# A three-stage layer on eight cores: tile halves a column apart, one fold unit per column, spread own-tile stages, residuals by 1 MB loads

## Chip, cores and metric

One Trainium2 chip, the same program on 8 cores, bf16 matmuls with f32 accumulation. The time is device microseconds of the slowest core for one execution, the median of the runs shown. No data passes between cores.

## What is computed

x is 2 sequences of 4096 tokens, 2048 wide. Three residual steps:

```
x = x + 0.5 * ffn(layernorm(x))
x = x + attention(layernorm(x))
x = x + 0.5 * ffn(layernorm(x))

ffn:  h = relu(x @ W1 + b1);  alpha = softmax(h @ W2 + b2)      # K = 8 experts
      vx = einsum('krd,bsd->bskr', V, x)                        # rank R = 64
      out = einsum('bsk,kdr,bskr->bsd', alpha, U, vx)
attention:  Q = x @ Wq.T (16 heads of 128);  latent_k, latent_v = x @ Wk.T, x @ Wv.T   # 64 wide
      q_latent = Q * q_to_latent;  logits = q_latent . latent_k / 8, causal,
      + 0.5 * the same logits within a band of 64;  ctx = softmax(logits) @ (latent_v * v_up)
      out = ctx @ Wo.T
```

## The kernel before

A core takes one of the two sequences and every fourth tile of 128 tokens of it: 8 own tiles. Keys and values need all 32 tiles, so each core runs the first ffn for all of them, in 8 blocks of 4 tiles (512 tokens), the last tile of each block being its own.

**One written order.** `phase1_order` and `phase2_order` give a list of tokens (stage, a, b, part), `ORDER`. TensorE, VectorE, ScalarE, GpSimd and SyncE each walk this list and emit only their own share of each token, with waits on counters. What comes first in the list comes first on every engine, and an engine that waits at a token holds all that stands behind it. `place_banks` deals out the PSUM banks: w0, w1 for W1; m0, m1, m2 for the fills (two of them while scores run, five after the last score); the one bank `ps_x` for T, KT, X2, ZT.

**The first ffn.** A block b has 16 columns of W1 (`W1`, L525, 16 matmuls of 512 columns; relu on ScalarE, L1184). Between the columns stand `U` of the block before (L632, residual and statistics on VectorE, L940, L945), the entry of the next block's tiles, the own tile of the block before and the folds. `tile_entry(b, t)` has four stages, one per column: statistics of both halves and the aggregate (`B1` L842, `R1` L850, on ScalarE L1160 to L1167), then `XN` (normalize a half, 128x1024, ScalarE L1175, into one of two buffers xn) and `XP` (8 transposes L651, copy L864). For the own tile of block b-1: `FZ` (aggregate L958; Ln and Exp L1196, L1199; kvs and nb L962, L964; the key and value tokens to L992), `XH` (normalize a half, L1206), `X2` (transposes into ps_x, L651, copy x2th L1219, store), `KT` (keys transposed, L642). After column 15 come `V` (L582, L587), Z, ZT, SP (softmax over experts and scaling).

**Folds.** Wq with q_to_latent and Wo with v_up are multiplied together on the chip in 32 + 32 units (`FQ` L691, `FO` L704). GpSimd loads a unit's weights (256 KB, L1264) into one of two buffers as soon as the unit two before it is done; VectorE copies the result (L1015, into mix) and SyncE stores it.

**The attention.** 576 steps `S` (scores L761, exp on ScalarE L1243), and three steps behind each its `CV` (L794). `spread` deals a list of fill tokens evenly over the steps of a query tile: `A`, `QS` (bounds of the softmax), `Q`, `CT`, `WO` (L819, residual L1131 into x1buf, statistics), `F3`, `XH` (VectorE L1046), `X3` (transposes L651, copy L1141), and the second ffn of own tiles 0 to 3 (a = 8). After the last step come CT, WO, X3 of tile 7 and the ffn of own tiles 4 to 7 (a = 9) with nothing beside it. The residuals of U and WO come by 256 KB loads into a ring of three (`xa`, L1325), each issued after the addition three before it; the outputs go through `yb`, L1359.

## Time and profile before

| | us |
|---|---|
| median of 3 runs (1593.67 to 1596.71) | 1593.77 |
| the profiled execution | 1587.46 |
| its span, slowest core (4) | 1585.9 |
| spans of the eight cores | 1560.2 to 1585.9 |
| TensorE matmul busy | 1400.5 (88%) |
| VectorE, ScalarE, GpSimd busy | 637.8, 555.0, 84.2 |
| mean granted TensorE clock, core 4 | 0.948 of full |

Busy time includes matmuls at the lower clock. Times in the trace are us from the start of the span. A wait is put down to the engine or transfer that came last. In core 4 the first block's W1 starts at 34.4, the scores at 964.6, the last CV ends at 1442.9, W1 of a = 9 runs from 1464.7 to 1522.7.

### The profile page before, as it was taken

To read this page: it belongs to the slowest core of one execution; us is meant where nothing else is said; L and a number is where in the kernel's file an instruction comes from. 1 tells how busy PE (TensorE), PEld (TensorE's weight loads), DVE (VectorE), ACT (ScalarE), POOL (GpSimd) and SP (SyncE) were. 2 spreads that over 40 slices of the span, in tenths; PEclk is the share of its full clock that TensorE was granted. 3 is DMA by queue.
4 is the path that set the end of the run, shared out by engine and by line. 5 is a ranking of instruction groups with operands and counts; after the bars stand their busy time and mean duration, and the time that the engine had idled before them with its cause. 6 is when DMAs were issued, how large, how long until landed. Compare 5 with 4: busy or idle time off the path is not lost.

```text
span 1585.9 us, 28813 instructions; the slowest of 8 cores (1560.2 to 1585.9 us)
## 1 busy us (share of the span) xinstructions
PE 1400.5 (88%) x9835; PEld 723.1 (46%) x9835; DVE 637.8 (40%) x1173; ACT 555.0 (35%) x1013; POOL 84.2 (5%) x107
## 2 busy tenths in 40 slices
PE   3968999889989989989999988888899998996993
PEld 2435545445444444444454434544455555553441
DVE  4212444544635635626434276345422313334022
ACT  3321131231221222222401104666567676872100
POOL 4000000000000100100000002000000000000000
PEclk9989999999999999999999999999899999997996
DMA  9996552783774863846747262032222111643417
GB/s 195 182 186 125 116 147 64 152 197 79 166 169 90 174 149 98 198 117 174 238 87 177 76 141 79 2 127 88 74 88 68 55 41 55 175 107 93 134 50 168
DMA packets 80651, 194.27 MB, mean 122 GB/s; under 512 B 8832, under 2 KB 17408, under 8 KB 78208
## 3 DMA queue, kind: packets, MB, share of 16 engines
q1 hardware_dynamic: 66976, 159.79, 36.0%
q0 software_dynamic: 13536, 32.64, 14.3%
q8 instruction: 86, 1.41, 0.4%
q14 instruction: 53, 0.43, 0.1%
...
## 4 chain that ended last, share of the span: by engine, by line
PE 72%; DMA 11%; DVE 9%; issue 5%; ACT 2%; SPq 1%; DVEq 0%; ACTq 0%; POOL 0%; POOLq 0%
PE ps_w L525 22%; PE ps_m L582 7%; PE ps_m L632 6%; PE ps_m L540 5%; PE ps_w L761 5%; PE ps_m L819 4%; PE ps_m L719 3%; PE ps_m L761 2%; PE ps_m L651 2%; DMA mix<-wq 2%; DVE st L842 2%; DMA xa<-x_d 2%; PE ps_x L794 2%; PE ps_kv L794 2%; PE ps_kv L587 2%
## 5 line engine op out<-in xcount | busy, mean ns | idle before, releaser
L525 PE MATMUL ps_w<-xh,w1s 128*128 128x512 bf16 x2048 | 477.4, 388 | 0.0
L525 PEld LDWEIGHTS ps_w<-xh,w1s 128*128 128x128 bf16 x2048 | 198.6, 100 | 236.1 <-issue 26.5
L1184 ACT ACTIVATE hb<-ps_w,cf_sb 128x512 bf16<-128x512 f32 x135 | 92.3, 684 | 441.3 <-PE ps_w L525 298.6
L632 PE MATMUL ps_m<-uw,sT 128*128 128x512 bf16 x620 | 157.1, 387 | 11.6 <-DVE w1s L952 8.5
L761 PE MATMUL ps_w<-w1s,kt_sb 65*128 65x512 bf16 x384 | 148.4, 397 | 8.4 <-ACT q2l_sb L1243 5.3
L582 PE MATMUL ps_m<-vw,xh 128*128 128x512 bf16 x512 | 146.5, 388 | 0.0
L1243 ACT ACTIVATE vupt_sb<-ps_w 128x512 bf16<-128x512 f32 x192 | 111.5, 598 | 49.0 <-PE ps_kv L794 22.1
L1243 ACT ACTIVATE q2l_sb<-ps_w 128x512 bf16<-128x512 f32 x192 | 111.2, 597 | 44.8 <-PE ps_x L794 18.4
L940 DVE SCALAR_TENSOR_TENSOR xa<-ps_m,sg,xa 128x512 f32<-128x512 f32 x96 | 71.5, 745 | 118.0 <-PE ps_m L632 116.1
L651 PE MATMUL ps_m<-cb_sb,xn 128*128 128x128 bf16 x640 | 56.3, 239 | 69.9 <-ACT xn L1175 37.7
L587 PE MATMUL ps_kv<-wkv_sb,xh 128*128 128x128 bf16 x512 | 113.7, 222 | 0.0
L540 PE MATMUL ps_m<-xh,w1s 128*128 128x512 bf16 x400 | 99.6, 384 | 0.0
L632 PEld LDWEIGHTS ps_m<-uw,sT 128*128 128x128 bf16 x620 | 56.9, 99 | 77.7 <-issue 23.0
L761 PE MATMUL ps_m<-w1s,kt_sb 65*128 65x512 bf16 x192 | 76.3, 397 | 11.5 <-ACT q2l_sb L1243 10.6
L651 PEld LDWEIGHTS ps_m<-cb_sb,xn 128*128 128x128 bf16 x640 | 46.2, 107 | 87.3 <-issue 75.3
L864 DVE COPY xh<-ps_m 128x1024 bf16<-128x1024 bf16 x64 | 43.5, 682 | 96.7 <-PE ps_m L651 96.7
L842 DVE BATCH_NORM_STATS2 st<-xsb 128x6 f32<-128x512 f32 x116 | 71.7, 678 | 23.3 <-DMA xsb<-xt 23.3
L582 PEld LDWEIGHTS ps_m<-vw,xh 128*128 128x128 bf16 x512 | 51.7, 101 | 63.0 <-issue 7.7
L819 PE MATMUL ps_m<-w1s,xh 128*128 128x512 bf16 x240 | 68.3, 413 | 7.2 <-DMA w1s<-wop_d 6.1
L1175 ACT ACTIVATE xn<-xsb,nb,rr 128x1024 bf16<-128x1024 f32 x58 | 71.2, 1229 | 0.2 <-PE ps_m L651 0.2
L945 DVE BATCH_NORM_STATS2 st<-xa 128x6 f32<-128x512 f32 x96 | 66.6, 694 | 9.9
L1243 ACT ACTIVATE vupt_sb<-ps_m 128x512 bf16<-128x512 f32 x96 | 57.4, 598 | 23.7 <-PE ps_x L794 14.0
...
## 6 DMA issues: line engine op xcount, KB each, us to landing
xa<-xt SPq DMA_DIRECT2D x128, 256.0 KB, 5.3
xsb<-xt SPq DMA_DIRECT2D x58, 512.0 KB, 8.8
x_d<-x1buf SPq DMA_DIRECT2D x16, 1024.0 KB, 7.2
w1s<-w_d SPq DMA_DIRECT2D x32, 512.0 KB, 3.4
xa<-x_d SPq DMA_DIRECT2D x64, 256.0 KB, 4.4
w1s<-w POOLq DMA_DIRECT2D x16, 512.0 KB, 35.3
mix<-wq POOLq DMA_DIRECT2D x32, 256.0 KB, 7.0
mix<-wop POOLq DMA_DIRECT2D x32, 256.0 KB, 6.4
```

What stands on the lines that cost most here:

```text
L525: mm = t.matmul(pw[:, :], w1s[:, 2048 * b + 128 * k:2048 * b + 128 * k + 128], xh[a % 2][:, 512 * k:512 * k + 512], start=(k == 0), stop=( ...
L540: mm = t.matmul(pw[:, :], w1r[i % 4][:, 128 * k:128 * k + 128], x3t[:, k, :], start=(k == 0), stop=(k == 15))
L582: mm = t.matmul(pv[:, :], lhs, vw[:, 512 * k:512 * k + 512], start=(k == 0), stop=(k == 15))
L587: t.matmul(ps_kv[:, 128 * b:128 * b + 128], lhs, wkv[:, 128 * k:128 * k + 128], start=(b == 0 and k == 0), stop=False, skip_group_check=True)
L632: mm = t.matmul(pu[:, :], sl[:, 128 * c:128 * c + 128], uw[:, 2048 * c + 512 * nn: 2048 * c + 512 * nn + 512], start=(c == 0), stop=(c == 3))
L651: mm = t.transpose(pt[:, 128 * c:128 * c + 128], xn[(n - 1) % 2][:, 128 * c: 128 * c + 128], ident)
L761: mm = t.matmul(pw[:, :], kt_sb[:, 128 * i:128 * i + 128], qat[j % 2][:, 512 * hg:512 * hg + 512], start=True, stop=not extra)
L819: mm = t.matmul(bank_of(key)[:, :], cvt[a % 4][:, 128 * c:128 * c + 128], wb[:, 2048 * c + 512 * b: 2048 * c + 512 * b + 512], start=(c == ...
L842: op = v.bn_stats(st1[:, 12 * b + 6 * h:12 * b + 6 * h + 6], buf[:, 512 * h:512 * h + 512])
L940: v.scalar_tensor_tensor(dst, bank_of(key)[:, :], sg[a % 3][:, g:g + 1], xa[i % 3][:, :], ALU.mult, ALU.add).then_inc(S['x1'], 1)
L1184: s.activation(hb[b % 4][:, :], pw[:, :], AF.Relu, bias=b1[:, b:b + 1]).then_inc(S['relu'], 1)
L1243: s.activation(probs[a % 4], bank_of(key)[:, :], AF.Exp).then_inc(S['ex'], 1)
```

## The change

- `tile_entry`: XP of a tile's first half moves one stage later, next to that of the second half.
- `phase1_order`: FZ and XH of the own tile come ahead of the column's entry stages (B1, R1). The second XH moves to column 15, the second X2 behind V's first tile (`back_half`). Fold units: one per column from column 2, in blocks 2 to 6, instead of 16 a block in blocks 2 to 5.
- `phase2_order`: F3 and both XH stand together (`own_parts`), X3's two parts later; Q(7) moves ahead of CT(1), WO(0) ahead of CT(2); U(8) starts at the end of query tile 6, and its last seven units stand behind the last score.
- Buffers: a second x1 buffer for odd own tiles (`x1b`), in place of the query buffers; yb has two slots, in `wkv`.
- Residuals of a = 9: four 1 MB loads (`x9`) issued behind WO(7)'s store, in place of sixteen 256 KB loads; the additions are in place and stored from there. W1 of a second-ffn block waits for the last X3 half at part 2 instead of part 0.

```diff
@@ -32,26 +32,29 @@
-    return [('V', a, 0, 0), ('Z', a, 3, 0), ('V', a, 1, 0), ('ZT', a, 0, 0),
-            ('V', a, 2, 0), ('SP', a, 0, 0), ('SP', a, 1, 0), ('V', a, 3, 0)]
+    own = [('X2', a - 1, 1, 0)] if a > 0 else []
+    return ([('V', a, 0, 0)] + own
+            + [('Z', a, 3, 0), ('V', a, 1, 0), ('ZT', a, 0, 0),
+               ('V', a, 2, 0), ('SP', a, 0, 0), ('SP', a, 1, 0),
+               ('V', a, 3, 0)])
...
             [('XN', b, 2 * t, 0)],
-            [('XP', b, 2 * t, 0), ('XN', b, 2 * t + 1, 0)],
-            [('XP', b, 2 * t + 1, 0)]]
+            [('XN', b, 2 * t + 1, 0)],
+            [('XP', b, 2 * t, 0), ('XP', b, 2 * t + 1, 0)]]
...
     for t in range(4):
-        o += first[t][1] + first[t][2][1:]
+        o += first[t][1] + first[t][2]
         if t < 2:
             o += first[t + 2][0]
-        o += first[t][2][:1] + first[t][3]
+        o += first[t][3]
     for b in range(NB):
@@ -80,29 +83,24 @@
                     o.append(('U', b - 1, u, 0))
+            if b > 0 and m == (13 if late else 12):
+                o += [('FZ', b - 1, 0, 0), ('XH', b - 1, 0, 0)]
             o += at.get(m, [])
             if b > 0:
-                if m == (13 if late else 12):
-                    o += [('FZ', b - 1, 0, 0), ('XH', b - 1, 0, 0)]
                 if m == (14 if late else 13):
                     o.append(('X2', b - 1, 0, 0))
-                if m == 14:
-                    if not late:
-                        o.append(('KT', b - 1, 0, 0))
+                if m == (15 if late else 14):
+                    o.append(('KT', b - 1, 0, 0))
+                if m == 15:
                     o.append(('XH', b - 1, 1, 0))
-                elif m == 15:
-                    if late:
-                        o.append(('KT', b - 1, 0, 0))
-                    o.append(('X2', b - 1, 1, 0))
             if b == 1 and m == 0:
...
                 o += [('WU', 0, 0, 2 * m - 2), ('WU', 0, 0, 2 * m - 1)]
-            if 2 <= b <= 5 and m >= 2:
-                for f in range(16 * (m - 2) // 14, 16 * (m - 1) // 14):
-                    f += 16 * (b % 2)
-                    o.append(('FQ', f // 2, f % 2, 0) if b < 4 else
-                             ('FO', f // 4, f % 4, 0))
+            f = 14 * (b - 2) + m - 2
+            if b >= 2 and m >= 2 and f < 64:
+                o.append(('FQ', f // 2, f % 2, 0) if f < 32 else
+                         ('FO', (f - 32) // 4, f % 4, 0))
         o += back_half(b)
@@ -112,13 +110,15 @@
 def wo_parts(j):
-    return ([('WO', j, n, p) for n in range(4) for p in range(2)]
-            + [('F3', j, 0, 0)])
+    return [('WO', j, n, p) for n in range(4) for p in range(2)]
+
+
+def own_parts(j):
+    return [('F3', j, 0, 0), ('XH', 8 + j, 0, 0), ('XH', 8 + j, 1, 0)]
...
 def x3_parts(j):
-    return [('XH', 8 + j, 0, 0), ('X3', j, 0, 0),
-            ('XH', 8 + j, 1, 0), ('X3', j, 1, 0)]
+    return [('X3', j, 0, 0), ('X3', j, 1, 0)]
@@ -203,25 +203,30 @@
-    w9 = w1_parts(9, 0, 16)
+    u8 = u_parts(8)
     o += spread(0, prep(1) + q_parts(5) + qt(1))
     o += spread(1, prep(2) + q_parts(6)[:4] + ct(0) + q_parts(6)[4:] + qt(2))
-    o += spread(2, prep(3) + ct(1) + q_parts(7) + qt(3))
-    o += spread(3, prep(4) + ct(2) + wo_parts(0) + x3_parts(0) + wo_parts(1)
-                + qt(4) + x3_parts(1))
-    o += spread(4, prep(5) + ct(3) + wo_parts(2) + x3_parts(2) + wo_parts(3)
-                + qt(5) + x3_parts(3) + w1_parts(8, 0, 4))
+    o += spread(2, prep(3) + q_parts(7) + ct(1) + qt(3))
+    o += spread(3, prep(4) + wo_parts(0) + ct(2) + own_parts(0)
+                + wo_parts(1)[:4] + x3_parts(0) + wo_parts(1)[4:] + qt(4)
+                + own_parts(1))
+    o += spread(4, prep(5) + wo_parts(2)[:2] + ct(3) + x3_parts(1)
+                + wo_parts(2)[2:] + own_parts(2) + wo_parts(3)[:4]
+                + x3_parts(2) + wo_parts(3)[4:] + own_parts(3) + qt(5)
+                + x3_parts(3) + w1_parts(8, 0, 4))
     o += spread(5, prep(6) + w1_parts(8, 4, 6) + ct(4) + w1_parts(8, 6, 12)
...
                 + w1_parts(8, 14, 16) + v_parts(8) + qt(7) + wo_parts(4)
-                + x3_parts(4))
-    o += spread(7, u_parts(8)[:4] + ct(6) + u_parts(8)[4:] + wo_parts(5)
-                + x3_parts(5) + wo_parts(6) + x3_parts(6))
+                + own_parts(4) + u8[:2])
+    o += spread(7, u8[2:5] + ct(6) + x3_parts(4) + wo_parts(5) + own_parts(5)
+                + u8[5:8] + x3_parts(5) + wo_parts(6) + own_parts(6)
+                + u8[8:11] + x3_parts(6))
     for n in range(576 - LAG, 576):
         o.append(('CV', n, 0, 0))
-    o += [('CE', 7, 3, 0)] + ct(7) + wo_parts(7) + x3_parts(7)
-    o += w9 + v_parts(9) + u_parts(9)
+    o += [('CE', 7, 3, 0)] + u8[11:14] + ct(7) + u8[14:15] + wo_parts(7)
+    o += own_parts(7) + u8[15:] + x3_parts(7)
+    o += w1_parts(9, 0, 16) + v_parts(9) + u_parts(9)
     return o
@@ -446,16 +454,9 @@
                  vupt[:, 512:1024]]
-        yb = [w1s[:, 2048 * 12 + 1024 * i:2048 * 12 + 1024 * i + 1024].bitcast(
-            F32) for i in range(8)]
-
-        def y_slot(n):
-
-
-            if n < 16:
-                return n % 4, n // 4
-            return n % 8, (n - 16) // 8 + (4 if n % 8 < 4 else 0)
-
+        x1b = [x1buf, w1s[:, 2048 * 12:2048 * 14].bitcast(F32)]
+        yb = [wkv[:, 1024 * i:1024 * i + 1024].bitcast(F32) for i in range(2)]
+        x9 = [w1s[:, 4096 * i:4096 * i + 4096].bitcast(F32) for i in range(4)]
@@ -534,8 +535,8 @@
                         t.wait_ge(R['wrl'][i % 4], 16 * (i // 4 + 1))
-                        if b == 0:
-                            t.wait_ge(S['x3e'], 8 * (a - 8) + 8)
+                    if b == 0 and p in (0, 2):
+                        t.wait_ge(S['x3e'], 8 * (a - 8) + 7 + p // 2)
                     for k in range(4 * p, 4 * p + 4):
@@ -926,9 +927,10 @@
                     n = N_U[key]
-                    i = N_XA[key] - 1
+                    i = N_XA.get(key, 0) - 1
                     v.wait_ge(S['u'], n)
-                    v.wait_ge(R['xal'][i % 3], 16 * (i // 3 + 1))
+                    if a <= 8:
+                        v.wait_ge(R['xal'][i % 3], 16 * (i // 3 + 1))
                     if a < NB:
@@ -944,13 +946,19 @@
                                    dst).then_inc(S['b2'], 1)
+                    elif a == 8:
+                        y = n - 129
+                        if y >= 2:
+                            v.wait_ge(R['yst'][y % 2], 16 * (y // 2))
+                        v.tensor_tensor(yb[y % 2], bank_of(key)[:, :],
+                                        xa[i % 3][:, :],
+                                        ALU.add).then_inc(S['x1'], 1)
                     else:
-                        y = n - 129
-                        sl, had = y_slot(y)
-                        if had > 0:
-                            v.wait_ge(R['yst'][sl], 16 * had)
-                        v.tensor_tensor(yb[sl], bank_of(key)[:, :],
-                                        xa[i % 3][:, :],
+                        g, nn = b // 4, b % 4
+                        if nn == 0:
+                            v.wait_ge(R['x2r'][g], 16)
+                        dst = x9[g][:, 512 * nn:512 * nn + 512]
+                        v.tensor_tensor(dst, bank_of(key)[:, :], dst,
                                         ALU.add).then_inc(S['x1'], 1)
@@ -1044,7 +1052,7 @@
                     v.tensor_scalar(xn[(n - 1) % 2][:, :],
-                                    x1buf[:, 1024 * b:1024 * b + 1024],
+                                    x1b[a % 2][:, 1024 * b:1024 * b + 1024],
                                     r2[:, 3:4], nb[:, 0:1], ALU.mult,
@@ -1121,13 +1129,13 @@
                     v.wait_ge(R['xal'][i % 3], 16 * (i // 3 + 1))
-                    if b == 0:
-                        v.wait_ge(S['xh2'], N_XN[('XH', 7 + a, 1)])
-                        if a == 0:
-                            v.wait_ge(S['x1st'], 128)
-                        else:
-                            v.wait_ge(S['x2st'], 16 * a)
-                    dst = x1buf[:, 512 * b:512 * b + 512]
+                    if b == 0 and a == 0:
+                        v.wait_ge(S['xh2'], N_XN[('XH', 7, 1)])
+                        v.wait_ge(S['x1st'], 128)
+                    if b == 0 and a >= 2:
+                        v.wait_ge(S['xh2'], N_XN[('XH', 6 + a, 1)])
+                        v.wait_ge(R['x2s'][a % 2], 16 * (a // 2))
+                    dst = x1b[a % 2][:, 512 * b:512 * b + 512]
                     v.tensor_tensor(dst, bank_of(key)[:, :], xa[i % 3][:, :],
@@ -1320,7 +1328,7 @@
                     j = 4 * (a - 8) + b // 4
-                    y.wait_ge(S['x2st'], 16 * (j + 1))
+                    y.wait_ge(R['x2s'][j % 2], 16 * (j // 2 + 1))
                     src = x2_d[j][:, 512 * (b % 4):512 * (b % 4) + 512]
@@ -1350,19 +1358,24 @@
                 elif st == 'U':
-                    i = N_XA[key]
+                    n = N_U[key] - 129
                     if a < NB:
...
                     else:
-                        n = N_U[key] - 129
                         y.wait_ge(S['x1'], N_U[key])
+                        dst = yout[n // 4][:, 512 * (b % 4):
+                                           512 * (b % 4) + 512]
+                    if a == 8:
+                        y.dma_start(out=dst, in_=yb[n % 2]).then_inc(
+                            R['yst'][n % 2], 16)
+                    if a == 9:
                         y.dma_start(
-                            out=yout[n // 4][
-                                :, 512 * (b % 4):512 * (b % 4) + 512],
-                            in_=yb[y_slot(n)[0]]).then_inc(
-                                R['yst'][y_slot(n)[0]], 16)
-                    if i + 2 < len(XA_LIST):
-                        load_xa(i + 2)
+                            out=dst,
+                            in_=x9[b // 4][:, 512 * (b % 4):
+                                           512 * (b % 4) + 512]
+                            ).then_inc(S['y9'], 16)
+                    elif N_XA[key] + 2 < len(XA_LIST):
+                        load_xa(N_XA[key] + 2)
                 elif st == 'FZ':
@@ -1419,10 +1432,16 @@
                     if b == 3:
-                        y.dma_start(out=x2_d[a], in_=x1buf[:, :]).then_inc(
-                            S['x2st'], 16)
-            for i in range(8):
-                y.wait_ge(R['yst'][i], 96 if i < 4 else 32)
+                        y.dma_start(out=x2_d[a], in_=x1b[a % 2][:, :]).then_inc(
+                            R['x2s'][a % 2], 16)
+                    if b == 3 and a == 7:
+                        for i in range(4):
+                            y.wait_ge(R['x2s'][i % 2], 48 + 16 * (i // 2))
+                            y.dma_start(out=x9[i], in_=x2_d[4 + i]).then_inc(
+                                R['x2r'][i], 16)
+            for i in range(2):
+                y.wait_ge(R['yst'][i], 128)
+            y.wait_ge(S['y9'], 256)
     return nc
```

The instruction order at three places. ScalarE in block 3, behind the relu of column 12; before, with L1184 the relu, L1160 to L1167 R1, L1196 to L1206 FZ and XH of the own tile, L1175 XN, L1219 the copy x2th:

```order
L1160 ACTIVATE tmp<-mv,cf_sb 128x1
L1163 ACTIVATE rr<-tmp 128x1
L1165 ACTIVATE sg<-tmp 128x1
L1167 ACTIVATE hr<-tmp,cf_sb 128x1
L1196 ACTIVATE tmp<-mv,cf_sb 128x4
L1199 ACTIVATE r<-tmp 128x4
L1206 ACTIVATE xn<-x1buf,nb,r 128x1024
L1184 ACTIVATE hb<-ps_w,cf_sb 128x512
L1175 ACTIVATE xn<-xsb,nb,rr 128x1024
L1219 ACTIVATE x2th<-ps_x 128x1024
L1184 ACTIVATE hb<-ps_w,cf_sb 128x512
L1175 ACTIVATE xn<-xsb,nb,rr 128x1024
```

and now (L1192 relu, L1204 to L1214 FZ and XH, L1168 to L1175 R1, L1183 XN, L1227 x2th):

```order
L1204 ACTIVATE tmp<-mv,cf_sb 128x4
L1207 ACTIVATE r<-tmp 128x4
L1214 ACTIVATE xn<-x1buf,nb,r 128x1024
L1168 ACTIVATE tmp<-mv,cf_sb 128x1
L1171 ACTIVATE rr<-tmp 128x1
L1173 ACTIVATE sg<-tmp 128x1
L1175 ACTIVATE hr<-tmp,cf_sb 128x1
L1192 ACTIVATE hb<-ps_w,cf_sb 128x512
L1183 ACTIVATE xn<-xsb,nb,rr 128x1024
L1227 ACTIVATE x2th<-ps_x 128x1024
L1192 ACTIVATE hb<-ps_w,cf_sb 128x512
L1183 ACTIVATE xn<-xsb,nb,rr 128x1024
```

FZ and XH moved ahead of R1; R1 now stands between them and the next relu, and x2th still follows that relu and XN.

TensorE at the end of block 3, before (L525 column of W1, L651 transposes of xn, L691 fold unit, L642 KT, L582 the first of V):

```order
L525 MATMUL ps_w<-xh,w1s 128x512 x16
L651 MATMUL ps_m<-cb_sb,xn 128x128 x8
L642 MATMUL ps_x<-cb_sb,ktok 64x128 x4
L691 MATMUL ps_m<-q2l_sb,mix 128x64 x8
L525 MATMUL ps_w<-xh,w1s 128x512 x16
L651 MATMUL ps_m<-cb_sb,xn 128x128 x8
L651 MATMUL ps_x<-cb_sb,xn 128x128 x8
L691 MATMUL ps_m<-q2l_sb,mix 128x64 x16
L582 MATMUL ps_m<-vw,xh 128x512
```

and now (L526, L652, L692, L643, L583):

```order
L526 MATMUL ps_w<-xh,w1s 128x512 x16
L643 MATMUL ps_x<-cb_sb,ktok 64x128 x4
L692 MATMUL ps_m<-q2l_sb,mix 128x64 x8
L526 MATMUL ps_w<-xh,w1s 128x512 x16
L652 MATMUL ps_m<-cb_sb,xn 128x128 x16
L692 MATMUL ps_m<-q2l_sb,mix 128x64 x8
L583 MATMUL ps_m<-vw,xh 128x512
```

One fold unit instead of two ahead of V, both next-tile transposes behind column 15, and the own tile's second ones no longer ahead of V.

SyncE's transfers from WO(7) to the end, before (L1325 residual loads, L1422 store of x2, L1329 W1 columns, L1359 outputs):

```order
L1325 DMA xa<-x_d 128x512 x4
L1422 DMA x_d<-x1buf 128x2048
L1329 DMA w1s<-w_d 128x2048 x12
L1359 DMA yout<-w1s 128x512
L1325 DMA xa<-x_d 128x512
L1359 DMA yout<-w1s 128x512
```

and now (L1333, L1435, L1440 the 1 MB loads, L1369 outputs of U(8), L1337 W1 columns, L1372 outputs of U(9)):

```order
L1333 DMA xa<-x_d 128x512 x5
L1435 DMA x_d<-w1s 128x2048
L1440 DMA w1s<-x_d 128x2048 x4
L1369 DMA yout<-wkv_sb 128x512 x3
L1337 DMA w1s<-w_d 128x2048 x12
L1372 DMA yout<-w1s 128x512 x16
```

The four 1 MB loads and three outputs of U(8) now stand between the store of x2 and the W1 columns, and no load stands among the last outputs.

## Rows read from the trace of the kernel before

**Rows 1.** The page, part 1: busy us, share of the span, instructions.

```profile
PE 1400.5 (88%) x9835; PEld 723.1 (46%) x9835; DVE 637.8 (40%) x1173; ACT 555.0 (35%) x1013; POOL 84.2 (5%) x107
```

**Rows 2.** Waits of TensorE: line waited for, us in total, times, longest.

```profile
PE ps_m L651 <- DVE xn L1046: 28.9, 14, 4.2
PE ps_m L691 <- DMA mix<-wq: 15.5, 7, 3.5
PE ps_x L651 <- ACT xn L1206: 12.7, 6, 2.3
...
PE ps_m L704 <- DMA mix<-wop: 8.0, 4, 3.3
```

**Rows 3.** Sums over stretches at half clock: five behind folds, six behind X3.

```profile
sum 23.80, PE 19.34 PEld 9.20 DVE 9.85 ACT 2.47 POOL 3.05; mean PE 3.87 PEld 1.84 DVE 1.97 ACT 0.49 POOL 0.61
...
sum 36.10, PE 33.11 PEld 18.73 DVE 10.18 ACT 14.64 POOL 0.00; mean PE 5.52 PEld 3.12 DVE 1.70 ACT 2.44 POOL 0.00
```

**Rows 4.** Timeline of TensorE, column 8 of block 2: start, us [idle before].

```profile
303.15 0.39 PE L691 MATMUL ps_m<-q2l_sb,mix 128*128 128x64 bf16 x8 [2.80 <-DMA mix<-wq]
305.67 0.58 PE L691 MATMUL ps_m<-q2l_sb,mix 128*128 128x64 bf16 x8 [2.13 <-DMA mix<-wq]
```

**Rows 5.** Timeline, columns 12 to 14 of block 3.

```profile
440.92 2.46 DVE L842 BATCH_NORM_STATS2 st<-xsb 128x6 f32<-128x512 f32 x4
...
442.08 0.69 ACT L1184 ACTIVATE hb<-ps_w,cf_sb 128x512 bf16<-128x512 f32 x1 [5.46 <-PE ps_z L554]
...
446.14 0.16 DVE L962 TENSOR_TENSOR kvs<-r,sg 128x4 f32<-128x4 f32 x1 [0.79 <-ACT r L1199]
...
447.84 0.42 DVE L992 TENSOR_REDUCE kn<-ksq 128x4 f32<-128x256 bf16 x1
...
448.02 0.61 PE L651 MATMUL ps_x<-cb_sb,xn 128*128 128x128 bf16 x8 [2.25 <-ACT xn L1206]
...
449.37 1.01 ACT L1219 ACTIVATE x2th<-ps_x 128x1024 bf16<-128x1024 bf16 x1
...
452.69 0.41 PE L642 MATMUL ps_x<-cb_sb,ktok 128*64 128x128 bf16 x4
```

**Rows 6.** The page, part 5: normalization of a half on ScalarE.

```profile
L1175 ACT ACTIVATE xn<-xsb,nb,rr 128x1024 bf16<-128x1024 f32 x58 | 71.2, 1229 | 0.2 <-PE ps_m L651 0.2
```

**Rows 7.** Timeline from the last CV to the first W1 of a = 9.

```profile
1442.60 0.30 PE L794 MATMUL ps_kv<-vtok,vupt_sb 128*128 128x65 bf16 x2
...
1455.83 0.69 DVE L1131 TENSOR_TENSOR x1buf<-ps_w,xa 128x512 f32<-128x512 f32 x1 [0.24 <-PE ps_w L819]
...
1459.87 1.01 PE L651 MATMUL ps_m<-cb_sb,xn 128*128 128x128 bf16 x8 [4.22 <-DVE xn L1046]
...
1462.75 1.01 PE L651 MATMUL ps_m<-cb_sb,xn 128*128 128x128 bf16 x8 [1.87 <-DVE xn L1046]
...
1464.70 0.58 PE L540 MATMUL ps_w<-xh,w1s 128*128 128x512 bf16 x1 [0.94 <-DVE xh L1141]
```

**Rows 8.** Chain that ended last: start, us, what; at three places.

```profile
173.22 1.73 PE ps_m L632 x8
...
1038.02 0.32 SPq L1413
...
1041.26 12.32 DMA w1s<-wop_d
```

**Rows 9.** DMA issues of 1038 to 1054 and 1060 to 1465: KB each, us to landing.

```profile
w1s<-wop_d SPq DMA_DIRECT2D x8, 512.0 KB, 7.5
...
x_d<-x1buf SPq DMA_DIRECT2D x8, 1024.0 KB, 5.5
...
yout<-w1s SPq DMA_DIRECT2D x16, 256.0 KB, 5.0
```

**Rows 10.** The last 45 us: busy, clock, DMA share, GB/s; VectorE's waits.

```profile
1541.00:1586.00 45.00, 18.11 (x64) 5.96 (x62) 11.04 (x17) 0.00 (x0) 0.00 (x0) 0.68 0.76 169
...
DVE w1s L952 <- DMA xa<-x_d: 26.2, 11, 3.8
```

9 lines of the change are left out of this document (6 added, 3 removed), and 2 rows, old and new, of the table SIGNALS.

## The prediction, made before the changed kernel ran

> **What bounds the kernel.** I read the page first, then who waits for whom on TensorE, then the clock of the stretches behind those waits, then the timeline at three places. All numbers are of core 4, the slowest, in an execution of 1587.46 us, 6.3 us under the median of 1593.77. TensorE is busy for 88% of the span, and no other engine for more than 40% [rows 1]: the time is TensorE's work, plus its waits, plus what the clock takes after them. The reader should see in [rows 2] that the waits belong to few pieces: the transposes of normalized halves (L651) and the fold units (L691, L704). In [rows 3] the granted clock behind them is half, 1.2 instead of 2.4 GHz, in stretches that are full of work; this work would take half as long. The end is another matter: there VectorE's last additions wait for 256 KB loads [rows 10].
>
> **Fold units, one per column.** Columns 8 and 15 of blocks 2 to 5 had two units each. A unit's load goes out when the unit two before it is done, so the second of a pair has little time: [rows 4] show 2.13 us behind a first that had waited 2.80. For such loads TensorE waits 15.5 + 8.0 = 23.5 us [rows 2]. Spread out, each load has two columns, about 10 us. The 2.80 fell on a first unit, and I keep it and one of 0.7, and count the other 20.0. The short waits for VectorE's copies (column 5) come from the statistics ahead of them and stay. The five slow stretches behind fold units hold 19.34 us of work [rows 3], of which half, 9.7, goes. The units' own work only moves; block 6 gets 8 of them and one of the short waits, 0.7. Sum: -20.0 - 9.7 + 0.7 = **-29.0**. If no wait went, it would be 0; if all went, -34.
>
> **Own tile before the statistics.** In blocks 2 to 6 TensorE waits about 2.2 us in column 13 for the own tile's first half (12.7 us in six places [rows 2]), since VectorE does the next tile's statistics, 2.46 us, ahead of FZ [rows 5]. Now FZ and XH come first, and that wait goes: relu ends at 442.77, and Ln and Exp bring kvs to about 443.5, where it was 446.14; XH can end by 445.1, and TensorE wants it at 448.02 - 2.25 = 445.8. But ScalarE now has R1 behind XH and ahead of column 13's relu, and R1 needs the statistics. From kvs: 2.1 us for the rest of FZ (446.14 to 448.26), 2.46 statistics, 0.4 aggregate, 1.0 for R1's activations, and 2.7 for relu, XN and the copy x2th, together 8.7, so 452.2. TensorE comes to KT at 445.8 + 0.4 + 0.2 + 3.45 = 449.8. KT uses the one bank ps_x, which that copy frees, and **waits 2.4 us there**. Before, x2th ended at 450.38, ahead of KT at 452.69. So in these five blocks the wait moves on by a column, and the clock loses as before: 0. The Z and T stages see no change. In block 0 the transposes come a column later, so after a late load TensorE resumes with a W1 column instead of waiting for one normalization more (1229 ns [rows 6]); in block 1, where the statistics stay ahead, XH no longer stands behind XN. I count one such activation each, **-2.4**; the bounds are 0 and -4. The second transposes of the own tile cost 0.4 behind V's first tile, as before.
>
> **Own-tile stages spread in the attention.** XH, transposes, XH, transposes stood back to back, and TensorE waited 28.9 us in 14 places for xn [rows 2]; 4.22 + 1.87 of them are in the tail [rows 7], which leaves 22.8. Now both halves are written together and the transposes stand 8 to 25 steps later, and a second x1 buffer lets the next WO go ahead. These waits go, and with them half of the 33.11 us of work in six slow stretches [rows 3], 16.6. Scores and fills cover them; without this cover the 28.9 would be back. What is late next is a bank, since the fills share two. The scores' waits behind QS stay, as QS and ScalarE's order there don't change, and WO(0)'s wait for its weights, whose loads and use move forward by about as much. Sum: **-39.4**; with half of it given back, -20.
>
> **The tail before W1(9).** Seven units of U(8) move behind the last score. Two units take 1.73 us [rows 8], seven 6.05, which the attention no longer has. U11 must wait until U9 is stored, in a ring of two, and CT's copy stands behind it on VectorE; WO(7) starts some 3 us later than before, while its four additions then wait less. I put the last of them 14.5 us after the last CV, before 13.6 (1442.9 to 1456.52 [rows 7]).
> Then SyncE stores x2 (1 MB), issues three 1 MB loads, **waits for the store to land** (5.5 us [rows 9]), issues the fourth, and only then stores U13. U15's addition waits for that store, and X3's copies, which W1(9) needs, stand behind U15 on VectorE. Ahead of U13's store the queue holds 0.25 + 1 + 4 MB. Eight loads of 512 KB took from 1038.02 to 1053.58, 15.6 us for 4 MB [rows 8]; 5.5 MB take 21.4. The least is a store issued at +7 that lands in 3.3; the largest, at the 169 GB/s of [rows 10], 34 us. I take 21.4, by the nearest row, large pieces behind one another. W1(9) starts 0.5 + 21.4 + 0.7 (U15) + 0.7 (copy) + 0.25 = 23.5 us after the last WO addition, before 8.2 [rows 7], and TensorE has nothing else. Balance: 15.3 + 0.9 - 6.05, and 1 us more of slow clock: **+11.2**.
> The Trainium skill ("DMA: Bandwidth & Descriptors", Bandwidth) gives each core about 358 GB/s when both of an HBM domain stream. As an estimate from that page the queue would take 16 us and the sum be 5 us less. The eight loads moved 4.19 MB in 15.6 us, 269 GB/s, and I go by them.
>
> **The end.** 16 additions, 16 loads and 16 stores of 256 KB took 45 us in one queue [rows 10]. Now the residuals lie in SBUF and 4.19 MB of stores remain. TensorE's 16 units and two transposes put the last addition some 14 us after the first, at 1555, and the end at 1558; stores at 169 GB/s give 1566; I take 1561, nearer the first since the loads go: **-25** (20 to 28).
>
> Sum: -29.0 - 2.4 - 39.4 + 11.2 - 25 = -84.6, and 1593.8 - 84.6 = **1509.2**. The bounds of the small costs make it 1496 to 1522.
>
> **Rivals.**
> - *The store overtakes* (0.15). If the queue doesn't hold U13's store behind 4 MB, W1(9) starts near +12: 1498. For it: a store alone is quick. Against: the last of the eight loads landed 12.32 us after its issue [rows 8], behind the others. The Trainium skill ("DMA: Bandwidth & Descriptors", Queues, rings and completion order) says that completion is not first-in-first-out per issuing engine, though each ring is consumed in order.
> - *KT doesn't wait* (0.10). If R1 ends sooner than I add up, five waits of 2.2 and 5 us of clock go: 1493.
> - *Waits come back in the attention* (0.13). F3 and two XH hold VectorE for 3 us at a stretch, next to QS. If half of the 39.4 returns before scores or banks: 1529. Against: VectorE is 40% busy [rows 1].
> - *Fold loads are late all the same* (0.04), in block 6 beside the stores of W1: 1523.
> - *The ring of two stops the attention* (0.03). Fourteen units of U(8) wait for the store two before. At the median landing of 5.0 us [rows 9], if all of it fell on TensorE, this costs 70; from 6.0 us each it eats the whole gain, and at twice the median it is 140 and 1649, slower. Against: units stand three to five steps apart and a landing runs beside them.
> The instruction order does what the change says, so no rival rests on that.
>
> **Numbers.** The forecast has 0.55, and 1496 to 1522. For 8 in 10 I take in the two faster rivals in part and the returned waits: 1487 to 1532. A measurement of this kernel can tell 0.2%, 3 us, from no change. Faster 0.95, within 0.2% 0.02, slower 0.03, which is the last rival.
>
> **What would show it.** In the new profile: the folds' waits for a DMA down from 23.5 to some 4 us; in blocks 2 to 6 no wait of the first ps_x transposes for xn, but 2 to 2.5 us of KT behind x2th; hardly a wait for VectorE's xn in the attention; a stop of 15 to 18 us before W1(9), with U15 waiting for a store; about 20 us from the first U(9) addition to the end, and no load in it. I am wrong if KT doesn't wait, if W1(9) starts less than 18 us after the last WO addition, or if the attention isn't some 40 us shorter beside the 6 that moved.

## The result and the profile after

| | kernel before | changed kernel |
|---|---|---|
| median (three and four executions), same chip | 1593.77 us (1593.67 to 1596.71) | 1517.11 us (1511.88 to 1522.82) |
| ratio, 95% interval | 1 | 0.956 (0.952 to 0.960) |
| profiled execution | 1587.46 us | 1521.54 us |
| spans of the eight cores | 1560.2 to 1585.9 | 1499.2 to 1519.9 |

Executions in which the cores of one die show a lower granted clock and a longer span, or that lie over 1.5% above the fastest of their kernel, are left out of every median here and below.

Faster by 4.4% by the ratio on record; the two medians alone give 0.952, the lower end of its interval. The forecast was 1509.2 with 1487 to 1532 around it; as a ratio to the 1593.77 shown before it was 0.947, under the interval. The sum said -84.6; the medians differ by 76.7 us, the ratio makes it some 70, and the slowest cores' spans of the two profiled executions differ by 66.0: the change brought 8 to 19 us less than the sum said. Run again beside the last experiments, the changed kernel took 1511.88 us, 0.960 of before (0.954 to 0.965).

TensorE waits of the changed kernel, core 5, the slowest (line, what it waited for: us in total, times, longest):

```profile
PE ps_m L652 <- ACT xn L1183: 22.1, 3, 19.5
PE ps_w L541 <- DVE xh L1149: 19.7, 1, 19.7
PE ps_m L762 <- ACT q2l_sb L1251: 10.6, 5, 3.6
...
PE ps_x L643 <- ACT x2th L1227: 9.0, 5, 2.6
PE ps_w L762 <- ACT q2l_sb L1251: 7.6, 5, 3.6
PE ps_m L820 <- DMA w1s<-wop_d: 6.7, 1, 6.7
...
PE ps_m L705 <- DMA mix<-wop: 4.4, 3, 3.0
PE ps_w L652 <- DVE xn L1054: 3.6, 1, 3.6
...
PE ps_x L652 <- ACT xn L1214: 2.7, 1, 2.7
```

The first row is almost all the start of the program, and the 10.6 and 7.6 are the scores behind QS, which had 10.6 and 5.3 before on core 4. Of [rows 2] the 28.9 us for xn from VectorE are gone but for 3.6 in the tail, the folds' 23.5 for a DMA are 4.4 (8.5 on core 2), and the own tile's 12.7 in six places are 2.7 in one. Two rows are new: KT's 9.0 in five places, and one of 19.7 ahead of W1(9).

Where the time went, by stages: the median over the eight cores of one profiled execution each, worked out from the first and last instruction of a stage on each core (single cores differ by up to 16 us, and the granted clock falls in other places on each). "Blocks" is from block 2's first W1 to block 7's; it lies within the first column.

| kernel | to the first score | blocks | first score to last CV | last CV to W1(9) | W1(9) to the end |
|---|---|---|---|---|---|
| before | 960.3 | 556.0 | 477.7 | 20.0 | 113.6 |
| changed | 933.0 | 532.4 | 439.6 | 39.4 | 93.5 |
| changed, second profile | 930.9 | 529.9 | 439.8 | 39.3 | 93.5 |

On core 4 alone, whose rows the prediction used, the four steps are -30.7, -29.9, +20.8 and -26.2.

The attention of core 7, before and then changed (us, then busy time and instructions of PE, PEld, DVE, ACT and POOL, granted clock, DMA share, GB/s):

```profile
961.70:1436.30 474.60, 426.13 (x4007) 242.01 (x4007) 175.93 (x306) 316.00 (x605) 26.87 (x7) 0.94 0.25 79
```

```profile
926.00:1365.80 439.80, 408.95 (x3980) 235.85 (x3981) 170.16 (x299) 313.05 (x605) 26.87 (x7) 0.97 0.24 77
```

Of the 34.8 us that it lost, 17.2 are busy time (the moved units and the clock, 0.94 to 0.97) and 17.6 waits. Two cores of each profile lack the records of some 65 matmuls in this stage, so that their busy time reads some 5 us too low (cores 0 and 6 before, 2 and 4 changed). In the mean of the other six the stage lost 37.0: 19.1 busy (427.3 to 408.2), 17.9 waits. In the mean of all eight it lost 36.1.

KT in block 3, core 5: first VectorE, then ScalarE, then TensorE (start, duration, in brackets the idle time before and what ended it):

```profile
427.19 0.16 DVE L970 TENSOR_TENSOR kvs<-r,sg 128x4 f32<-128x4 f32 x1 [2.59 <-ACT r L1207]
...
429.22 2.46 DVE L843 BATCH_NORM_STATS2 st<-xsb 128x6 f32<-128x512 f32 x4
...
432.21 0.30 ACT L1168 ACTIVATE tmp<-mv,cf_sb 128x1 f32<-128x1 f32 x1 [3.40 <-DVE mv L851]
...
434.69 1.00 ACT L1227 ACTIVATE x2th<-ps_x 128x1024 bf16<-128x1024 bf16 x1
...
435.83 0.38 PE L643 MATMUL ps_x<-cb_sb,ktok 128*64 128x128 bf16 x4 [1.80 <-ACT x2th L1227]
```

From kvs to the end of x2th 8.50 us pass (427.19 to 435.69); the prediction added up 8.7. The statistics hold R1, R1 holds relu, XN and x2th on ScalarE, and x2th holds the bank that KT wants.

The tail of core 5 (SPq: SyncE's issues; a duration there includes what it waits between them):

```profile
1400.04 0.42 SPq L1435 DMA_DIRECT2D x_d<-w1s  x1
...
1400.56 8.58 SPq L1440 DMA_DIRECT2D w1s<-x_d  x4
...
1403.87 0.68 DVE L953 TENSOR_TENSOR wkv_sb<-ps_m,xa 128x512 f32<-128x512 f32 x1
1409.24 14.85 SPq L1369 DMA_DIRECT2D yout<-wkv_sb  x3
1422.99 0.69 DVE L953 TENSOR_TENSOR wkv_sb<-ps_m,xa 128x512 f32<-128x512 f32 x1 [18.45 <-DMA yout<-wkv_sb]
1423.60 0.68 DVE L1149 COPY xh<-ps_w 128x1024 bf16<-128x1024 bf16 x1
...
1424.42 1.87 PE L541 MATMUL ps_w<-xh,w1s 128*128 128x512 bf16 x4 [19.68 <-DVE xh L1149]
```

U14's addition is at 1403.87, U15's at 1422.99. Between them VectorE has nothing and waits for U13's store, which SyncE issued only at 1409.24, behind the four loads. X3's copies and W1(9) follow U15 at once.

In that stall core 5's queue moved 284 GB/s, core 2's 390 (same columns as the windows above; core 5 first):

```profile
1401.00:1422.00 21.00, 1.87 (x16) 1.63 (x16) 2.89 (x5) 0.28 (x2) 0.00 (x0) 0.54 0.94 284
```

```profile
1400.60:1415.00 14.40, 1.86 (x16) 1.63 (x16) 2.34 (x4) 0.00 (x0) 0.00 (x0) 0.50 1.00 390
```

### The profile page after: what moved, and what is told of

Its sections match the earlier page's. It is cut to its first block, busy times and chain, and to the rows that moved or that the text cites. A ratio compares the mean times of both kernels' runs of the same rounds, so it can differ in the third digit from the quotient of the medians.

```text
span 1519.9 us, 28762 instructions; the slowest of 8 cores (1499.2 to 1519.9 us)
## 1 busy us (share of the span) xinstructions
PE 1375.0 (90%) x9835; PEld 714.4 (47%) x9835; DVE 634.6 (42%) x1173; ACT 551.6 (36%) x1013; POOL 84.2 (6%) x107
## 4 chain that ended last, share of the span: by engine, by line
PE 72%; DMA 10%; DVE 8%; issue 5%; ACT 3%; SPq 1%; DVEq 0%; ACTq 0%; another core or an unknown queue 0%; POOL 0%; POOLq 0%
PE ps_w L526 23%; PE ps_m L583 7%; PE ps_m L633 6%; PE ps_m L541 6%; PE ps_w L762 5%; PE ps_m L820 3%; PE ps_m L720 3%; PE ps_m L762 3%; DMA xsb<-xt 2%; DVE st L843 2%; PE ps_kv L795 2%; PE ps_x L795 2%; PE ps_kv L588 2%; PE ps_w L541 2%; DMA yout<-wkv_sb 2%
## 5 line engine op out<-in xcount | busy, mean ns | idle before, releaser
L526 PE MATMUL ps_w<-xh,w1s 128*128 128x512 bf16 x2048 | 477.5, 388 | 10.6 <-ACT hb L1192 10.6
L526 PEld LDWEIGHTS ps_w<-xh,w1s 128*128 128x128 bf16 x2048 | 198.1, 100 | 248.6 <-issue 39.3
L1192 ACT ACTIVATE hb<-ps_w,cf_sb 128x512 bf16<-128x512 f32 x135 | 92.2, 683 | 449.7 <-PE ps_w L526 276.5
L762 PE MATMUL ps_w<-w1s,kt_sb 65*128 65x512 bf16 x384 | 145.1, 388 | 11.1 <-ACT q2l_sb L1251 7.6
L633 PE MATMUL ps_m<-uw,sT 128*128 128x512 bf16 x596 | 146.1, 379 | 3.6 <-DVE sp L912 2.6
L583 PE MATMUL ps_m<-vw,xh 128*128 128x512 bf16 x512 | 141.7, 379 | 3.3 <-DMA vw<-varr 2.0
L762 PE MATMUL ps_m<-w1s,kt_sb 65*128 65x512 bf16 x192 | 74.7, 389 | 11.8 <-ACT q2l_sb L1251 10.6
L583 PEld LDWEIGHTS ps_m<-vw,xh 128*128 128x128 bf16 x512 | 50.7, 99 | 63.8 <-issue 6.0
L652 PE MATMUL ps_m<-cb_sb,xn 128*128 128x128 bf16 x632 | 49.0, 233 | 27.4 <-ACT xn L1183 22.1
L1183 ACT ACTIVATE xn<-xsb,nb,rr 128x1024 bf16<-128x1024 f32 x58 | 71.2, 1230 | 0.2 <-PE ps_m L652 0.2
L1168 ACT ACTIVATE tmp<-mv,cf_sb 128x1 f32<-128x1 f32 x32 | 9.4, 294 | 155.1 <-DVE mv L851 155.1
```

The lines of the kernel that those rows point to most:

```text
L526: mm = t.matmul(pw[:, :], w1s[:, 2048 * b + 128 * k:2048 * b + 128 * k + 128], xh[a % 2][:, 512 * k:512 * k + 512], start=(k == 0), stop=( ...
L583: mm = t.matmul(pv[:, :], lhs, vw[:, 512 * k:512 * k + 512], start=(k == 0), stop=(k == 15))
L633: mm = t.matmul(pu[:, :], sl[:, 128 * c:128 * c + 128], uw[:, 2048 * c + 512 * nn: 2048 * c + 512 * nn + 512], start=(c == 0), stop=(c == 3))
L762: mm = t.matmul(pw[:, :], kt_sb[:, 128 * i:128 * i + 128], qat[j % 2][:, 512 * hg:512 * hg + 512], start=True, stop=not extra)
L1183: s.activation(xn[(n - 1) % 2][:, :], piece(8 * a + b)[0], AF.Identity, bias=nb1[:, g:g + 1], scale=rr1[:, g:g + 1]).then_inc(S['xh2'], 1)
L1192: s.activation(hb[b % 4][:, :], pw[:, :], AF.Relu, bias=b1[:, b:b + 1]).then_inc(S['relu'], 1)
```

## The experiments

All are edits of the changed kernel. They ran in three groups, each on one chip, beside the kernel before (medians 1582.92, 1580.48 and 1581.94). Since cores and executions differ by the clock, a cause is read from its own stage, as medians over the cores, and the time only tells whether anything else moved. The blocks are counted by TensorE's weight loads, of which no record is missing.

| kernel | median us | ratio to before (95%) | blocks | attention | last CV to W1(9) | W1(9) to the end |
|---|---|---|---|---|---|---|
| x9_in_w1 | 1499.14 | 0.949 (0.945 to 0.953) | 529.2 | 440.1 | 25.8 | 93.5 |
| x9_fourth | 1508.03 | 0.955 (0.951 to 0.959) | 531.2 | 441.7 | 36.1 | 92.7 |
| x3_first | 1503.82 | 0.955 (0.947 to 0.963) | 530.6 | 442.0 | 25.5 | 98.5 |
| kt15 | 1503.69 | 0.952 (0.947 to 0.958) | 520.2 | 440.5 | 39.1 | 93.0 |
| folds_paired | 1558.25 | 0.987 (0.982 to 0.992) | 562.7 | 444.4 | 40.1 | 94.8 |
| own_back | 1514.78 | 0.958 (0.954 to 0.962) | 525.7 | 439.8 | 38.5 | 93.3 |
| att_back | 1550.53 | 0.982 (0.977 to 0.987) | 532.2 | 480.8 | 37.8 | 93.3 |
| xa256 | 1519.62 | 0.965 (0.955 to 0.974) | 530.3 | 440.6 | 25.8 | 112.9 |
| after_again | 1511.88 | 0.960 (0.954 to 0.965) | 529.9 | 439.8 | 39.3 | 93.5 |
| x9_kt15 | 1488.26 | 0.943 (0.939 to 0.948) | 519.1 | 443.0 | 25.4 | 92.8 |
| x9_kt_x3 | 1484.19 | 0.939 (0.936 to 0.942) | 519.8 | 439.4 | 22.7 | 91.3 |
| u8_in | 1498.32 | 0.949 (0.946 to 0.952) | 529.5 | 445.2 | 17.3 | 91.9 |

**The stall before W1(9), first: the loads go later.**

```
     elif st == 'WO' and p == 1:      # the loop over x9[0..3] is removed here
     elif st == 'W1' and a >= NB and p == 3:
+        if a == 9 and b in (2, 4, 6, 8):
+            c = b // 2 - 1
+            y.wait_ge(R['x2s'][c % 2], 48 + 16 * (c // 2))
+            y.dma_start(out=x9[c], in_=x2_d[4 + c]).then_inc(R['x2r'][c], 16)
```

> The four 1 MB loads are issued behind columns 2, 4, 6 and 8 of W1(9); nothing else changes. Theory A (U13's store is held by SyncE's wait and by the 5 MB ahead of it in the queue, and W1(9) stands behind U15 on VectorE): W1(9) starts 9 to 11 us after the last WO addition in place of 24.6, TensorE's 19.4 us wait goes to some 4, and the time falls by 13 to 16 us, to about 1502. Rival B (the stall comes from TensorE's or VectorE's own work there, the units moved behind the last score): W1(9) starts where it did, time unchanged. Rival C (the loads are in time only because they go so early): the stall goes, but the first U(9) addition of each group waits for its load, and the end grows by what the start of W1(9) gains.

W1(9) starts 13.6 us sooner, 9.3 us after the last WO addition in place of 23.1 at the median, and the end stays at 93.5. No addition of a = 9 waits for a load: rival C is out, and so is B. What is left of the wait on core 2, U15's addition:

```profile
1392.27 0.69 DVE L953 TENSOR_TENSOR wkv_sb<-ps_m,xa 128x512 f32<-128x512 f32 x1 [3.70 <-DMA yout<-wkv_sb]
```

**Second: only the fourth load goes later** (the loop runs to three; the fourth stands behind column 2 of W1(9)).

> Only the fourth 1 MB load goes later (behind column 2 of W1(9)), so SyncE no longer waits for the x2 store before it issues U13's store, but 0.25 + 1 + 3 MB are still ahead of that. Theory A1 (the bytes ahead decide, one behind the other at some 250 GB/s): U13's store lands about 4.25 MB x 4 us = 17 us after the last WO addition, W1(9) starts 5 to 6 us sooner than in the changed kernel. Rival A2 (what holds it is SyncE's wait for the x2 store to land, and a store overtakes loads in the queue): it lands 5 us after its issue, and W1(9) starts 13 us sooner, as with all four moved.

Core 2:

```profile
1391.43 0.42 SPq L1439 DMA_DIRECT2D x_d<-w1s  x1
1391.95 2.90 SPq L1444 DMA_DIRECT2D w1s<-x_d  x3
1395.41 12.95 SPq L1369 DMA_DIRECT2D yout<-wkv_sb  x3
```

SyncE now issues U13's store at once, 4.0 us behind that of x2, and no longer waits for a landing. The store lands all the same only at 1407.17, 11.8 us later and 0.67 us behind the third load (1406.50). On the eight cores it lands 14.9 to 18.9 us after x2's store is issued, median 17.4, where theory A1 had 17; in every one the store of x2, the three loads and the store of U13 land in the order of issue. The start of W1(9) comes 3.3 us sooner (3.7 from the last WO addition), less than the 5 to 6 of theory A1 and far from the 13 of rival A2. So it is the bytes ahead; SyncE's wait cost little by itself, since what it held would have stood behind the loads anyway.

**Third: who waits.** The loads stay, the order of the last tokens changes:

```
-    o += own_parts(7) + u8[15:] + x3_parts(7)
+    o += own_parts(7) + x3_parts(7) + u8[15:]
```

> Tile 7's X3 transposes and copies stand ahead of U13, U14 and U15, the loads stay as they are. Theory A (X3's copies only wait since they stand behind U15 on VectorE): the copies are done 3 to 5 us after XH, W1(9) starts 8 to 11 us after the last WO addition, and the time falls by 10 to 15 us; part of the wait may come back at Z's copy in W1(9)'s column 4, if U15 still waits for U13's store. If the queue holds W1(9) in another way (the weights of its columns 4 and on, which are loaded behind the 4 MB), TensorE stops in columns 4 to 6 by 5 us or more and half of the gain or all of it is lost.

W1(9) starts 13.9 us sooner, but its columns take 5.0 us longer. Core 2's waits behind the last CV:

```profile
PE ps_m L541 <- DMA w1s<-w_d: 4.5, 1, 4.5
PE ps_w L652 <- DVE xn L1054: 4.2, 1, 4.2
```

The stall was VectorE's order, U15 ahead of X3's copies; and the same 4 MB then hold up a load of W1's weights for 4.5 us, which costs a third of the gain, where the last sentence of the expectation had half or all of it.

**KT a column later.**

```
-                if m == (15 if late else 14):
-                    o.append(('KT', b - 1, 0, 0))
-                if m == 15:
-                    o.append(('XH', b - 1, 1, 0))
+                if m == 15:
+                    o += [('KT', b - 1, 0, 0), ('XH', b - 1, 1, 0)]
```

> KT goes from column 14 to column 15 in blocks 2 to 6 (where it already is in block 1), ahead of the second XH. Theory (KT waits for ps_x to be freed by x2th's copy, 9.0 us in 5 places, and the clock falls behind each): the five waits go, blocks 2 to 6 get 9 us shorter by the waits and some 5 by the clock, and the time falls by 10 to 14 us. Rival (the wait moves on again, to the second X2 transposes or to ZT, which use the same bank): the sum of ps_x waits stays at 9 and the blocks keep their length.

The five waits are gone from the list, nothing takes their place, and the blocks are 12.2 us shorter than in the first profile of the changed kernel, 9.7 shorter than in the second. The first score comes 12.9 and 10.8 us sooner, within the 10 to 14 of the theory. (The edit moves KT in block 7 too, where the changed kernel had no such wait.) The waits were 9.0 us on core 5 and 9.5 on core 2, which leaves the clock between nothing and 3 us, not the 5 expected: blocks 2 to 6 had only 8.5 and 5.1 us at the lower clock in the two profiles of the changed kernel, and have 3.4 here.

**The folds back in pairs.**

```
-            f = 14 * (b - 2) + m - 2
-            if b >= 2 and m >= 2 and f < 64:
+            if 2 <= b <= 5 and m >= 2:
+                for f in range(16 * (m - 2) // 14, 16 * (m - 1) // 14):
```

> Only the fold units go back: 16 in each of blocks 2 to 5, two in columns 8 and 15. Theory (the second of a pair has no time for its load): the folds' waits for a DMA come back from some 3 us to about 20 us, the granted clock is half behind them, the stretch from block 2 to the first score is 25 to 30 us longer, and the time rises by 25 to 30 us, to about 1543; nothing moves behind the first score. Rival (those waits went with the new order of the own tile, not with the spreading): less than 8 us.

The first score comes at 962.2 instead of 933.0, 29.2 us later. Core 2, the waits of the blocks:

```profile
PE ps_m L693 <- DMA mix<-wq: 16.5, 6, 4.5
PE ps_x L644 <- ACT x2th L1228: 10.0, 5, 2.6
PE ps_m L706 <- DMA mix<-wop: 9.8, 5, 3.7
```

26.3 us of waits for loads are back (4.5 and 4.0 in the changed kernel on that core), and the time at the lower clock ahead of the first score rises from 27.3 to 52.9. The spreading alone is worth its whole term. The time moved by more, 0.987 against 0.956 to 0.960, some 43 to 49 us where 25 to 30 were expected; the profiled execution is the fastest of the four (1548.67), and its stages add up to 36 us more at the median of the cores, 29.2 of them ahead of the first score. What the other three lost beyond that was not profiled.

**The own tile's order back** (FZ and XH behind the entry stages, the second XH at column 14, X2 at 15, XP one stage earlier, as in the kernel before).

> Only the own tile's order in the blocks goes back (FZ and XH behind the statistics, the second XH and X2 in columns 14 and 15, XP of a first half next to XN). Theory (that part only moved five waits of about 2 us from X2 to KT, and is worth one shorter wait in block 0 and one in block 1): the waits of the first ps_x transposes for xn come back with 2.2 us each, KT's waits go, blocks 2 to 6 keep their length within 3 us, and the time changes by 0 to +4. Rival (the part brought its share of the 27 us that the blocks lost): +8 or more.

The waits in the blocks of core 2, changed kernel and then this one:

```profile
PE ps_x L643 <- ACT x2th L1227: 9.5, 5, 2.6
PE ps_m L692 <- DMA mix<-wq: 4.5, 3, 2.2
PE ps_m L705 <- DMA mix<-wop: 4.0, 1, 4.0
PE ps_m L692 <- DVE mix L1023: 2.8, 3, 0.9
PE ps_m L692 <- DVE x1buf L942: 1.7, 2, 1.0
PE ps_m L705 <- DVE x1buf L942: 1.5, 2, 0.8
PE ps_kv L588 <- DVE xh L865: 1.2, 2, 0.6
```

```profile
PE ps_x L653 <- ACT xn L1215: 10.8, 5, 2.3
PE ps_m L693 <- DMA mix<-wq: 3.6, 3, 3.0
PE ps_m L706 <- DMA mix<-wop: 2.8, 3, 1.5
PE ps_m L693 <- DVE mix L1024: 2.2, 3, 0.9
PE ps_m L706 <- DVE mix L1024: 1.5, 2, 0.8
```

The big wait only changed its name, 9.5 for 10.8. But the changed order has small ones that this one lacks: 3.2 us of fold units behind the additions into x1buf, since the unit of column 11 now meets them, and 1.2 of V behind the copy of column 15's transposes. The blocks are 4.2 to 6.7 us shorter without this part of the change (against its second and first profile), blocks 0 and 1 together 0.8 to 2.0 longer. In the whole time the two can't be told apart. Neither theory foresaw the sign.

**The attention's own-tile stages back to back.** After each of WO(0) to WO(6):

```
-    own_parts(j), later x3_parts(j)
+    [('F3', j, 0, 0), ('XH', 8 + j, 0, 0), ('X3', j, 0, 0),
+     ('XH', 8 + j, 1, 0), ('X3', j, 1, 0)]
```

> Only F3, XH, X3, XH, X3 of own tiles 0 to 6 stand back to back again, right behind WO; U(8) stays where the change put it. By the prediction's term the attention gets 39 us longer: 22.8 of waits for xn and 16.6 of half-clock work. By the traces (between first score and last CV 38 us shorter at the median of the cores, 6 of it the moved units) it is 28 to 33 us. If U(8)'s move alone made part of that (fewer fills beside a full ScalarE), it is 20 to 25 us. Nothing changes ahead of the first score or behind the last CV.

The attention takes 480.8 instead of 439.6 us: 41.2. The waits for xn are back with 24.3 us in ten places on core 4, and the time at the lower clock rises from 27.3 to 73.4:

```profile
PE ps_m L655 <- DVE xn L1057: 24.3, 10, 4.1
```

So the spreading is worth at least what its term said, in these surroundings. But 480.8 is also 3.1 us more than the kernel before had, which did the seven units as well.

**The residuals by 256 KB again.** The four 1 MB loads are gone, U(9)'s residuals come through the ring xa, the additions still write into x9.

> Only the residuals of a = 9 come by sixteen 256 KB loads into the ring of three again, each issued two additions ahead; the additions still go into the big buffers and the stores start from there. Theory: the last part (first U(9) to the end) is some 20 to 25 us longer, since 8 MB and a load ahead of each addition go through the queue, and the stall before W1(9) shrinks by 13 to 15 us, since 4 MB no longer stand ahead of U13's store: the time rises by 6 to 11 us. So the 1 MB loads are worth 20 to 25 us, and where they are issued costs 14. Rival (what made the old end slow is the sharing of queue slots through yb, not the loads): the end stays near 20 us and the time falls by about 14.

The end is 19.4 us longer (112.9), the stall 13.6 shorter: +5.8, at the foot of the 6 to 11 that the theory gave. The rival of the shared slots is out. VectorE waits for the loads again:

```profile
DVE w1s L958 <- DMA xa<-x_d: 24.8, 13, 5.4
```

The three executions lie apart (1517.57, 1519.62 and 1536.82), so their median says little; the stages carry the verdict.

**The seven units back into the attention**, on top of x9_in_w1: `u8[8:]` stands in query tile 7, and none behind the last CV.

> On top of x9_in_w1 all sixteen units of U(8) go back into the last query tile; none stands behind the last score. By the prediction's term (seven units cost TensorE 6.05 us wherever they stand) the attention gets 6 us longer and the stretch from the last CV to WO's last product 3 to 5 us shorter, the transposes of tile 7 then wait some 4 us for xn: within 2 us of x9_in_w1. If moving them out had shortened the attention by little (the attention with seven units less lost some 38 and not 45.5 us, and with the own-tile stages back it was 3 us longer than before), it gets only 0 to 3 us longer, and the time falls by 2 to 5 us against x9_in_w1.

The attention gets 5.1 us longer than in x9_in_w1 and the stretch to W1(9) 8.5 shorter. The first part is the 6.05 of the term, all but 1 us: the units cost TensorE their work where they stand, and moving them out did shorten the attention. The second part is more than their work; with nothing of U(8) ahead of CT(7) and WO(7), no store of the ring of two holds VectorE there either. The time is that of x9_in_w1.

**The versions that combine them.**

> The changed kernel as it is, beside the others of this group on one chip, so that differences of 5 us can be told. Every theory: within 5 us of 1517, a ratio of about 0.956, the stages as in its first profile (attention about 440 us at the median of the cores, 25 us from the last WO product to W1(9)).

> The 1 MB loads behind columns of W1(9), and KT in column 15. If the two gains are apart in time and add, W1(9) starts 14 us sooner behind WO and blocks 2 to 6 are 8 us shorter: 20 to 24 us under the changed kernel of this group, ratio about 0.942. If the slower die's clock eats part of it: 12 to 18 us.

> As x9_kt15, and in the tail U13, U14, X3, X3, U15 instead of U13, U14, U15, X3, X3. In x9_in_w1 U15's addition still waited 3.7 us for U13's store and X3's copies behind it. Theory: with the two units ahead as cover and U15 behind, W1(9) starts 3 to 4 us sooner than with x9_kt15. Rival (the transposes wait for xn in its place, 5.4 us in x3_first, where nothing covered them): within 1 us of x9_kt15.

```
-    o += own_parts(7) + u8[15:] + x3_parts(7)
+    o += own_parts(7) + u8[15:17] + x3_parts(7) + u8[17:]
```

The two gains add: x9_kt15 is 23.6 us under the changed kernel of its group, with the blocks 10.8 shorter and W1(9) 13.9 sooner. With U13 and U14 as cover and U15 behind the copies, W1(9) starts 2.7 us sooner still, where 3 to 4 were expected. Core 5:

```profile
1385.87 0.76 PE L650 MATMUL ps_m<-cb_sb,xn 128*128 128x128 bf16 x8 [2.60 <-DVE xn L1052]
...
1387.40 1.91 PE L631 MATMUL ps_m<-uw,sT 128*128 128x512 bf16 x4
1389.10 3.86 PE L539 MATMUL ps_w<-xh,w1s 128*128 128x512 bf16 x16
```

x9_kt_x3 is the fastest: 1484.19 us, 0.939 of before and 27.7 us under the changed kernel of the same group.

## Why the prediction was right and where it was wrong

- **Folds, -29.0.** Right: undone alone, +29.2 at the first score. The waits for a DMA went to 4.4 us on core 5 and 8.5 on core 2, where the term left 3.5, and the clock with them.
- **Own tile before the statistics, -2.4.** The mechanism was right and the sign wrong. KT waits behind x2th in five blocks, 1.8 to 2.6 us in four of core 5 and 0.7 in one, where 2.4 was added up; the path to x2th came out within 0.2 us. Only blocks 0 and 1 gained, 0.8 to 2.0. What the step left out is what else the order moves: folds that now meet the additions, and V behind a copy. By the first score (933.0 and 930.9, and 927.7 without it) the part costs 3 to 5 us.
- **Attention, -39.4, and the moved units, -6.05.** This is the term that was mis-sized. Together -45.5; measured -38.1 at the median of the cores, -36.1 in their mean, -29.9 on core 4. The units are right: u8_in put them back for 5.1, and with each matmul counted up to the start of the next, U's share of the attention fell by 6.0. The waits fell by 17.9, not 22.8: some came back as scores behind exp (15.9 to 18.4 us on core 2), transposes behind the copies that free their bank, and U and T behind the store two before. The step said that a bank would be late next and gave it no price. The busy time other than the units' fell by 13.1, not 16.6 (cores with all their records). Halving was not the fault: on core 4 before, matmuls of 512, 128 and 65 columns follow each other after 216, 56 and 29 ns at full clock and after 427, 107 and some 56 at the lower one, short ones too. These two rows, 2.5 us apart on either side of a fall of the clock (granted 1.00 and 0.50), show it for eight matmuls of 128 columns:

```profile
1344.48 0.61 PE L651 MATMUL ps_m<-cb_sb,xn 128*128 128x128 bf16 x8 [3.54 <-DVE xn L1046]
...
1346.97 1.04 PE L651 MATMUL ps_m<-cb_sb,xn 128*128 128x128 bf16 x8
```

What was mis-sized is the work at the lower clock that goes: the time at that clock fell by 32.8 us (60.6 to 27.9) on the six cores, not 36.1, and the work in it by 30.0 (53.8 to 23.8), not 33.1. Half of that is 15.0; the 1.9 down to 13.1 stay open. On core 4 the lower clock lasted 37.5 us against 27.3 at the median core, which is part of its gap. The step that was off is thus the size of this term, waits and clock alike, and not its mechanism. What I can't settle: att_back, plus the seven units, would be some 8 us longer than the kernel before; its order of WO and CT is not that of before, and its lower clock lasts 13 us longer, but which of the moves does that was not tried. With it, the 41.2 of att_back is not what the spreading brought to the kernel before.
- **The tail, +17.2 to W1(9).** Right in mechanism and nearly in size: +19.4 at the median, +20.8 on core 4. From the last WO addition to W1(9) the median went from 7.9 to 23.1 us, where the sum had 8.2 to 23.5. U15's addition waits for U13's store behind 5.25 MB; dose and order were tested apart. The rival that the store overtakes is out: in x9_fourth SyncE issued it early and it landed behind the loads. The units ahead of CT and WO(7), with their ring of two, held these longer than I had added up: the last WO addition ends 17.6 us after the last CV at the median, where I had 14.5; without them, in u8_in, it is 12.4. The Trainium skill ("DMA: Bandwidth & Descriptors", Queues, rings and completion order) says completion is not first-in-first-out per issuing engine though each ring is consumed in order; here, loads and stores of SyncE's one queue landed in the order of their issue on all eight cores. By the same page's Bandwidth section, about 358 GB/s a core, the prediction had put 16 us beside its 21.4: from x2's store to U13's landing core 5 took 22.9 and core 2 took 17.3, with 284 and 390 GB/s in the rows above, and the median of the eight cores was 21.0. The figure lies between two cores of one chip, and the nearest row of the trace gave the median and the slowest core better.
- **The end, -25.** On core 4 -26.2. At the median of the cores -20.1, and the loads alone 19.4 by xa256: core 4 had the slowest end of all before, so its rows promised more than the other cores could give.
- **Sum.** -84.6 against -66.0 of the slowest cores' spans. The attention is 15.6 of the 18.6 between them. The range held since it reached to the rival of returned waits, which gave 1529 for half of the 39.4; some 8 of 45 came back. The rivals by which KT does not wait and the folds stay late are out. Of my own tests, the third failed: the attention isn't 40 us shorter beside the 6 that moved, but 32.
- **Ring of two** (slower): in the attention TensorE waited behind U(8)'s additions for 1.0 to 1.2 us on six cores, 2.8 and 3.9 on cores 5 and 4, nowhere near 70. Its last stores there landed 2.7 to 5.1 us after their issue on cores 2 and 5, beside the steps between two units.
